# Latent attention on eight cores: the rope groups' place in a key tile, and the PSUM banks of the own latent keys

### What does this kernel compute?

```python
xn = _layernorm(x)                                    # (2, 4096, 4096)
# attention, on xn
c_q = xn @ w_q_down                                   # rank 1536
q_nope = (c_q @ w_q_up_nope)  per head, 128 wide
q_rope = apply_rope(c_q @ w_q_up_rope)                # 32 heads x 64
c_kv = xn @ w_kv_down                                 # latent keys, 512
k_rope = apply_rope(xn @ w_k_rope)                    # 64, shared by all heads
q_lat = einsum('bhsd,hdr->bhsr', q_nope, wuk)
scores = (einsum(q_lat, c_kv) + einsum(q_rope, k_rope)) / sqrt(192)
probs = softmax(causal(scores))
attn = einsum(einsum(probs, c_kv), wuv) @ w_out
# sparse branch, on xn: top 16 of 64 experts of rank 16
x = x + attn + ffn(xn)
```

### Which lines change?

The rope groups, before the F numbered 2, 4, ..., 32, become those numbered 5, 7, ..., 35: the first F of each of the first 16 tiles. Their R, which before followed the next F, now stands between the two KV halves of the same tile. In the own part of the front, KV of odd tiles writes to banks 0 and 1, that of even tiles to banks 4 and 5, so that KV of tile n waits for the evictions of tile n-2 and no longer for those of tile n-1. The KV of the other 24 tiles stays in banks 4 and 5. The load of the first attention weights, which waits for the last rope group, is keyed to F 38 in place of F 36.

```diff
-        self.ropes = list(range(2, 34, 2))
+        self.ropes = list(range(5, 37, 2))
...
             s += [("T", n, 3), ("KV", n, 0)]
+            if i < 16:
+                s.append(("R", 5 + 2 * i, 0))
             s.append(("KV", n, 1))
...
     def fill(self):
         self.steps.append(("F", self.nf, 0))
-        if self.nf - 1 in self.ropes:
-            self.steps.append(("R", self.nf - 1, 0))
         self.nf += 1
...
+        def kv_bank(n):
+
+            return 0 if n < 8 and n % 2 == 1 else 4
...
-                    if n > 0 and q == 0:
-                        e.wait_ge(s_ck, n)
-                        e.wait_ge(v_kr, n)
+                    kb = kv_bank(n)
+                    if n == 1 and q == 0:
+                        e.wait_ge(ev_p[0], (U_F - 1) // 2 + 1)
+                    if n > 1 and q == 0:
+                        e.wait_ge(s_ck, n if n >= 8 else n - 1)
+                        e.wait_ge(v_kr, n if n >= 8 else n - 1)
...
-                        e.matmul(bank(4)[:, 0:512], lhs, wkv3[:, dc, 0:512], start=(dc == 0), stop=(dc == 31))
-                        m = e.matmul(bank(5)[:, 0:64], lhs, wkv3[:, dc, 512:576], start=(dc == 0), stop=(dc == 31))
+                        e.matmul(bank(kb)[:, 0:512], lhs, wkv3[:, dc, 0:512], start=(dc == 0), stop=(dc == 31))
+                        m = e.matmul(bank(kb + 1)[:, 0:64], lhs, wkv3[:, dc, 512:576], start=(dc == 0), stop=(dc == 31))
...
-            kr, ct, sn = bank(5)[:, 0:64], ktab[n % 2][:, 0:64], ktab[n % 2][:, 64:128]
+            kr, ct, sn = bank(kv_bank(n) + 1)[:, 0:64], ktab[n % 2][:, 0:64], ktab[n % 2][:, 64:128]
...
-                    e.copy(ckvtm[n % 2][:], bank(4)).then_inc(s_ck, 1)
+                    e.copy(ckvtm[n % 2][:], bank(kv_bank(n))).then_inc(s_ck, 1)
...
-                if u == U_F + 36:
+                if u == U_F + 38:
                     e.wait_ge(ev_p[(U_F + front.ropes[15]) % 2], (U_F + front.ropes[15]) // 2 + 1)
                     pool_load_pair(e, 0)
                     pool_load_pair(e, 1)
```

### Where does the old version spend its time?

The page is one execution under the profiler, slowest core; times in us unless marked ns, Lnnn a source line. Parts: engine busy times, 40 slices in busy tenths (PEclk is TensorE's granted clock), DMA queues, the critical chain, the costliest instruction groups (busy, mean ns, idle before and its releaser), DMA issues.

```text
span 2916.1 us, 54398 instructions; the slowest of 8 cores (2903.9 to 2916.1 us)
## 1 busy us (share of the span) xinstructions
PE 2723.6 (93%) x18672; PEld 1420.6 (49%) x18672; DVE 1399.1 (48%) x2793; ACT 1406.6 (48%) x2167; POOL 226.9 (8%) x392
## 2 busy tenths in 40 slices
PE   2799998999999999999999999999999689999999
PEld 2444444455555555555555555555555334444444
DVE  5311003555544267777777777777777610000000
ACT  5200003555556577778777778877887410000000
POOL 0000000000000001111111111111111110000000
PEclk9899999999999999999999999999999899999999
DMA  9265434665465168888778778878777986666563
GB/s 268 49 110 106 91 58 122 163 176 147 139 191 171 49 113 148 152 151 140 135 140 147 140 145 149 147 137 142 142 138 142 177 177 143 141 147 142 135 142 91
DMA packets 700969, 404.25 MB, mean 139 GB/s; under 512 B 620256, under 2 KB 640864, under 8 KB 687008
## 3 DMA queue, kind: packets, MB, share of 16 engines
q1 hardware_dynamic: 681696, 305.35, 47.1%
q0 software_dynamic: 19008, 95.43, 19.5%
HBM read 304.97 MB, written 39.85 MB: 118 GB/s over the span
## 4 chain that ended last, share of the span: by engine, by line
PE 76%; DMA 9%; ACT 8%; issue 2%; SPq 2%; ACTq 1%; DVE 1%; DVEq 0%; POOL 0%; POOLq 0%
PE ps L593 15%; PE ps L382 12%; PE ps L518 7%; PE ps L462 7%; PE ps L512 7%; PE ps L536 7%; PE ps L572 6%; DMA probsT<-probs 5%; PE ps L540 5%; PE ps L598 4%; ACT probs L942 3%; PE ps L482 3%; DMA wqrb<-wqr 2%; SPq L1131 1%; ACT xn_b L832 1%
## 5 line engine op out<-in xcount | busy, mean ns | idle before, releaser
L942 ACT ACTIVATE probs<-ps,stats 128x1024 bf16<-128x1024 f32 (+1 forms) x640 | 659.7, 1031 | 102.8 <-DVE stats L786 58.7
L593 PE MATMUL ps<-woutb,attn_cat 128*128 128x512 bf16 x2048 | 456.0, 380 | 0.1
L572 PE MATMUL ps<-vtm,probsT 128*128 128x130 bf16 x4608 | 372.2, 221 | 48.1 <-DMA probsT<-probs 47.1
L536 PE MATMUL ps<-kfm,qnp 128*128 128x512 bf16 x1152 | 357.2, 383 | 32.2 <-ACT probs L942 30.0
L572 PEld LDWEIGHTS ps<-vtm,probsT 128*128 128x128 bf16 x4608 | 303.1, 98 | 154.5 <-issue 98.3
L593 PEld LDWEIGHTS ps<-woutb,attn_cat 128*128 128x128 bf16 x2048 | 200.8, 98 | 243.4 <-issue 3.3
L382 PE MATMUL ps<-xnfmB,wbuf 128*128 128x512 bf16 (+1 forms) x1344 | 291.8, 379 | 1.3 <-DVE xnfmB L663 1.3
L817 DVE TENSOR_TENSOR outb<-ps,xdb 128x512 f32<-128x512 f32 x64 | 44.1, 691 | 513.3 <-PE ps L598 458.1
L790 DVE TENSOR_REDUCE stats<-ps 128x1 f32<-128x1024 f32 x192 | 235.1, 1224 | 99.8 <-PE ps L540 95.7
L518 PE MATMUL ps<-wuvb,ckvfm 128*128 128x256 bf16 x2048 | 266.9, 274 | 0.0
L512 PE MATMUL ps<-ckvfm,wukb 128*128 128x512 bf16 x1024 | 264.1, 381 | 0.4
(11 more groups left out here) (117 smaller groups left out, 2654.7 us busy)
## 6 DMA issues: line engine op xcount, KB each, us to landing
xbuf_b<-xkv SPq DMA_DIRECT2D x48, 1024.0 KB, 7.3
woutb<-wout POOLq DMA_DIRECT2D x15, 2048.0 KB, 15.5
xbuf_a<-xkv SPq DMA_DIRECT2D x16, 1024.0 KB, 16.3
xdb<-xkv SPq DMA_DIRECT2D x64, 256.0 KB, 6.4
out_own<-outb SPq DMA_DIRECT2D x64, 256.0 KB, 4.3
wbuf<-wqd POOLq DMA_DIRECT2D x12, 1024.0 KB, 10.0
wqnb<-wqn POOLq DMA_DIRECT2D x32, 384.0 KB, 6.6
probsT<-probs SPq DMA_TRANSPOSE x640, 3.0
```

What stands on the lines that cost most here:

```text
L536: e.matmul(pair(par)[:, j * 512:(j + 1) * 512], qnp[p % 2][:, (h % 2) * 1024 + qt * 128:(h % 2) * 1024 + (qt + 1) * 128], kfm[p % 2][h % 2 ...
L572: m = e.matmul(bank(4 + i % 2)[:, 0:130], probsT[i % NPT][:, k * 128:(k + 1) * 128], v4[h // 2 % 2][:, 8 * g + k, h % 2, :], start=(k == 0 ...
L593: e.matmul(bank(tt), attn3[:, fc, tt * 128:(tt + 1) * 128], w3[:, k, :], start=(half == 0 and k == 0), stop=False)
L942: e.activation(probs[i % NPR][:, 0:wid], pair(i % 2)[:, 0:wid], ACT.Exp, bias=nm[i % 8], scale=-1.0 if qt in blocks(qt, g) else 1.0).then_ ...
```

### How fast was the old version?

| | before |
|---|---|
| time, median of 3 runs | 2921.38 us (2919.99 to 2923.78) |
| the profiled execution: its time / span of its slowest core | 2917.6 us / 2916.1 us |
| spans of the 8 cores | 2903.9 to 2916.1 us |
| mean granted TensorE clock of the slowest core | 0.986 |
| TensorE matmul busy | 2723.6 us (93% of the span) |
| VectorE / ScalarE busy | 1399.1 us (48%) / 1406.6 us (48%) |
| TensorE's share of the chain that ended last | 76% |

### Faster or slower?

Change in run time: -0.9%.

The change makes the kernel faster: the ratio of after to before is 0.991, with a 95% interval of 0.9886 to 0.9934, that is 26 us less (19 to 33 us) than 2920.86 us, the median of four runs of the kernel before. Of its four runs the two at 2891.86 and 2898.32 us count; the other two (3178.4 and 3200.61 us, one die at a granted clock of 0.85 to 0.88, the other at 0.98) were disturbed and are left out.

A forecast was written before the change was run, and what follows sets the result against it. The prediction took TensorE to set the end of the front, so that removed waits reach the kernel's end. Savings of 14.6 + 7.6 + 3.1 = 25.3 us gave a forecast of 2897 us, between 2889 and 2909 us.

The forecast's parts named there:

- That the waits reach the end: Front: TensorE sets its end, so what is taken from its waits reaches the kernel's end; what follows is unchanged.
- The transposes behind R: Front, transposes after a rope's R: all 14.6 us in 14 waits for ScalarE to empty the ring bank should go.
- The own latent keys: Front, KV of own tiles: 7.6 us in 7 waits for the previous tile's rope go with a second bank pair.
- The first rope group: Front, first R's 5.2 us wait for VectorE: some 3.1 us go, 2.1 us stay as a wait of F 4.
- The rope weights: Front, waits for the rope weights, 3.5 us: may shrink or grow by some 2 us, counted as 0.
- The sum: Whole change: 14.6 + 7.6 + 3.1 = 25.3 us less, with no matmul added or dropped.
- The way to a slower kernel: Rotation ahead of normalization delays next tile's first T by 4.3 us in 16 tiles: 2965 us; chance of slower 0.04.

### Why was the prediction right, and where a term of it was not?

The main cause: TensorE sets the length of the front, and the change takes away idle time of TensorE there, above all 14 short waits of some 1.04 us each in which the input transposes behind a rope's R (the transposes of a rotated rope group) waited for ScalarE to empty a PSUM bank of the ring. With R between the two halves of a contraction, ScalarE empties it under the second half. When only the place of R was changed, and nothing else, 13 of the 14 waits went, the front (from the first latent keys of the own tiles to the first key matmul of attention) fell from 597.6 to 580.2 us (mean of 8 cores) and the time to 0.995 (0.9923 to 0.9978) of before; the whole change took the front to 567.8 us and gave 0.991 (0.9886 to 0.9934). Of the 17.4 us, 1.4 us are waits for the rope weights.

That the waits reach the end: right. The forecast said that what is taken from TensorE's waits in the front reaches the end of the kernel, since nothing behind it changes. The front lost 29.8 us in the mean of the 8 cores and the spans lost 29.8 us as well. The slowest cores of the two profiles differ by 25.8 us only: the front of the later one was 28.4 us shorter, it began 1.1 us later, and attention and output took 1.5 us more; attention alone varies from 1355 to 1371 us between cores and kernels.

The transposes behind R, forecast at 14.6 us: right, and a little small. All 14 waits are gone, and the stretch from the first to the last KV (the latent key matmuls) of the 24 tiles of other cores' rows, in which they lay, fell from 472.9 to 454.7 us; 1.75 of these 18.2 us are the weights' waits.

The own latent keys, forecast at 7.6 us: right, and a little small. Their stage fell from 72.9 to 64.2 us with the change, and to the same 64.2 us when only the banks were changed, with no wait turning up behind it. The Trainium skill, Perfetto Trace Analysis, section Matmuls, says that independent matmul groups should rotate through different PSUM banks so that the eviction of one overlaps the matmuls of the next; the trace agrees with these 8.7 us. Why both terms came out larger: the idle time that the view shows leaves a little out. The rows of TensorE around one such wait, before, core 0 (L462 and L463 are the two matmuls of one step of the contraction):

```profile
401.52 0.19 PE L463 MATMUL ps<-wkvcb,xnfmB 128*128 128x64 bf16 x1
401.55 0.38 PE L462 MATMUL ps<-wkvcb,xnfmB 128*128 128x512 bf16 x1
401.77 0.19 PE L463 MATMUL ps<-wkvcb,xnfmB 128*128 128x64 bf16 x1
403.19 0.38 PE L462 MATMUL ps<-wkvcb,xnfmB 128*128 128x512 bf16 x1 [1.23 <-DVE krtm L752]
```

In a running stream an L462 starts 0.03 us after the start of the L463 ahead of it, that is 0.16 us before the record of that L463 ends (401.55 against 401.71 us). Without the wait the last row would have started at 401.80 us and not at 403.19 us: 1.39 us were lost where the view shows 1.23 us. Seven waits that showed 7.6 us cost 7 x 0.16 = 1.1 us more, which makes the 8.7 us. At the same price the 14 waits behind R cost 2.2 us more than the 14.6 us (an estimate from these rows).

The first rope group, forecast to give 3.1 of its 5.2 us: this term failed. The step was that with a plain group in its place TensorE's next group, F 4 (the last projection group ahead of the 24 tiles), would be held by VectorE's normalization of a row tile and an eviction alone, with 1.22 us for the eviction where the rotation took 4.3 us. The normalization was not the last thing that ended there: a plain group is evicted into a staging buffer, and the store that had to leave this buffer stood in the DMA queue behind 4 MB of row loads and landed after 18.9 us. VectorE stood idle for it for 3.96 us, and without these the wait would have been the forecast's 2.1 us. So F 4 waited 6.1 us on the slowest core, where the first R had waited 5.2 us; in the mean of the cores 3.3 against 4.2 us. With one of the two row tiles loaded behind the stores the wait fell to at most 2.4 us. The late store could have been seen ahead of the change: in the trace of the kernel before, core 0, the store of the same group F 0 landed after 15.6 us, and there the rotation did not need its buffer. The Trainium skill, DMA: Bandwidth & Descriptors, section Queues, rings and completion order, says that a transfer's completion increment lands only after every earlier write of the same DMA engine; the late landing behind the loads agrees with it, though no run here separates that rule from a queue that is merely served in order.

What neither the forecast nor the view of waits holds is the clock behind this wait. After the 6.1 us without work TensorE was granted 0.50 of its clock, the lower of its two levels (1.2 GHz), and F 4 took 8.00 in place of 5.34 us; on the slowest core before, the rope group behind the 5.2 us took 7.43 us. Taken as how much longer the groups behind this wait took than at full clock, this cost 1.9 us before and 0.9 us after in the mean of the cores: after, four cores waited 5.1 to 6.1 us and lost clock, and the four that waited 0.7 to 1.6 us lost none. So in the mean of the cores the term gave 0.9 us of wait and 1.0 us of clock; between the slowest cores it took 0.9 us of wait and 0.2 us of clock.

The rope weights, forecast as no change: they gave 3.5 us on the core that was slowest before and 1.75 us in the mean of the cores. The landing of their four loads, from the view of their tile (issue to landing), before, core 0:

```profile
DMA to landing us min/median/max: 13.2/16.8/17.7
```

And after, core 4, in the same view:

```profile
DMA to landing us min/median/max: 12.5/12.9/13.4
```

The load is issued at the end of a rope group and needed at the start of the next, one tile later, in both kernels. In the mean of the 8 cores (medians of the three loads in the front) it lands after 16.1 us before and after 12.9 us with the change; with only the place of R changed it is 12.9 us too, and with only the banks changed 16.4 us. So it is the place of R that lets the weights land earlier, not that of the rope groups. What makes way for them was not tried by itself. In the order of issue, on core 0 before, 2 MB of a row tile went out 1.0 us ahead of each of these loads; with the place of R changed the row load stands behind R's store in the list of steps and went out 6.0 us after them (core 2), which fits.

The sum: 25.3 us were forecast, and 26 us (19 to 33 us) were measured. On the slowest cores of the two profiles, by waits, it is 14.6 + 7.6 - 0.9 + 3.5 = 24.8 us, and the front lost 28.4 us; 24 waits at 0.16 us make 3.8 us of the difference, and the clock, which cost 2.44 us before and 2.66 us after, takes 0.2 us back, which gives the 28.4 us. In the mean of the cores 14.6 + 7.6 + 0.9 + 1.8 us of waits, 3.6 us of overlap and 1.0 us of clock make 29.5 of the 29.8 us. That the sum came so near is in part luck: the failed term was made good by the weights, which were counted as 0, and by what each wait costs on top.

The way to a slower kernel that the forecast named, the rotation ahead of the normalization making the next tile's first transposes wait: it did not happen. The normalization ended 5.4 us before those transposes in the tile that was read, and on none of the 8 cores is there such a wait in the trace.

### What carries over to other kernels?

When an engine is busy nearly all the time, look for its short waits that repeat (14 times 1 us), find which buffer each waits for, and put the step that fills this buffer ahead of a long stretch that does not need it: here a changed place in the order of steps gave 17.4 of 29.8 us. Count a little more for each than its idle time shows (0.16 us here), and behind a long wait look at the granted clock and at the length of the next group. Before a step is put in another's place, list everything that the new step waits for, its staging buffer and the store that empties it included, and look at what stands ahead of that store in its queue.

### What did the hardware show that was not expected?

The wait at the start of the 24 tiles is uneven between neighbouring cores. In each pair of cores 0 and 1, 2 and 3, 4 and 5, 6 and 7, the core whose first own KV came later (counted from the start of its own span, by 0.1 to 3.3 us) had the longer stretch from the last own KV to the first KV of the 24 tiles, by 0.4 to 7.8 us; this held in all 24 pairs of the six traces. Part of it is the clock: in after, core 4 waited 5.2 us longer than core 5 ahead of F 4 and lost 2.7 us to the clock behind it, which together make up the 7.8 us but for the rounding. In the kernel before, core 0 began the own KV 2.2 us later than core 1, and its ScalarE could start on row tile 8 only 11.1 us after it began to copy out the last own latent key (467.39 to 478.49 us), that of core 1 after 9.1 us (465.26 to 474.39 us). That the two cores of a pair compete for something in these loads would fit; the Trainium skill, HBM Reference, section Specifications (TRN2), says that two cores share a domain's bandwidth. No run here shows that this is the cause.
